# A window-attention block with a reordered first stage, split bias and sample transfers, keys two windows ahead, and dense TensorE products at the stage change

### What is the reference?

```python
B, C, H, W = 4, 128, 56, 56          # 8 heads of 16 channels, windows of 8 x 8, 49 windows
xn = group_norm(x)
q = conv1x1(xn, Wq, bq)
o = dwconv3x3(dwconv3x3(dwconv3x3(q, dw1, 2), dw2, 2), dw3, 2)   # per group of 64 channels
o = gelu(o / sqrt(1 + 1e-5) * gamma + beta)
off = tanh(conv1x1(o, off_w)) * [1/H, 1/W] * 2                   # 784 sample points per window
samp = bilinear(xn, off + grid)                                  # C x 49 windows x 784 samples
k, v = conv1x1(samp, Wk, bk), conv1x1(samp, Wv, bv)
attn = softmax(wq * C**-0.5 @ k + posembed_bias)                 # 64 queries x 784 keys, per head and window
x = x + conv1x1(attn @ v, Wp, bp)
t = tokens(x)
t = t + attention(layer_norm(t)); t = t + top2_experts(layer_norm(t))
```

### What does the change do?

- First stage: the image arrives in seven pieces from two queues, with a semaphore for each; each small input has a semaphore of its own. ACT makes the 27 tap diagonals, in place of POOL, ahead of the square root, and loads function tables early. POOL no longer splits the queries: DVE takes both subtractions, five of the first kind between the first and the second convolution, the others behind the second. The store of the query parts moves into the next block.
- The rows of the patch table that lie beyond the image are filled by 14 transfers, not 32.
- The bias table (5408 KB) arrives in four transfers that ACT issues in the `sample` block.
- The samples leave in four stores of 144 per window and three of 72 from compact halves of the buffers. ACT issues the copies of the first three windows' samples; the last store waits for these copies. The weights for the windows are loaded after the second store.
- Keys are made two windows ahead, not three. ACT issues the six transfers of window 0's keys.
- PE runs two extra 512-column products at the end of `sample`, and eight ahead of the first window; no result of theirs is used. One exponential is run early on ACT.

```diff
-FULL = NS // STORE
-LEFT_OVER = NS - FULL * STORE
+FULL = 4
+ENDS, END_STORE = 3, 2 * SET
+SLACK = FULL * STORE + ENDS * END_STORE - NS
 OFFSETS = (SETS - 1) * SET + C
-STORES = FULL + 1
+STORED = ((0, 2, 4, 5), (1, 3, 6))
...
-                sp.dma_start(t[:, 0:FIRST * ROWT], d["x_win"][:, 0:FIRST * ROWT]).then_inc(x_in[0], DMA)
-                for dst, src in ((gmat, d["group_mean"]), (ident, d["identity"])):
-                    sp.dma_start(dst[:], src).then_inc(consts_in, DMA)
+                for i in range(0, WH, 2):
+                    sp.dma_start(t[:, cols_of(i)], d["x_win"][:, cols_of(i)]).then_inc(x_in[i], DMA)
+                    if i == 0:
+                        sp.dma_start(ident[:], d["identity"]).then_inc(ident_in, DMA)
+                sp.dma_start(gmat[:], d["group_mean"]).then_inc(gmat_in, DMA)
                 front.load(sp, d)
                 front.load_means(sp)
-                sp.wait_ge(third_part, BY_DVE)
-                sp.wait_ge(third_by_dve, WH - BY_DVE)
-                sp.dma_start(d["qw_parts"].rearrange("p c t -> c p t"), parts).then_inc(front.q_stored, DMA)
...
-                pool.wait_ge(params_in, PARAMS * DMA)
-                pool.wait_ge(consts_in, 2 * DMA)
-                for n in range(3):
-                    shape = [C, TAPS, C]
-                    pool.tensor_tensor(diagonals[:, n], ident[:].unsqueeze(1).to_broadcast(shape),
-                                       taps[:, n].unsqueeze(2).to_broadcast(shape), ALU.mult).then_inc(diag_ok, 1)
-                for i in range(WH):
-                    cols = slice(i * ROWT, (i + 1) * ROWT)
-                    pool.wait_ge(first_part, i + 1)
-                    pool.tensor_tensor(q_win[:, cols], q_win[:, cols], parts[:, 0, cols], ALU.subtract).then_inc(rest_ok, 1)
-                    if 0 < i <= BY_DVE:
-                        third(pool, i - 1, third_part)
...
+                def rest(i):
+                    dve.wait_ge(first_part, i + 1)
+                    dve.tensor_tensor(q_win[:, cols_of(i)], q_win[:, cols_of(i)], parts[:, 0, cols_of(i)], ALU.subtract).then_inc(rest_ok, 1)
+
+                def third(i):
+                    dve.wait_ge(second_part, i + 1)
+                    dve.tensor_tensor(parts[:, 2, cols_of(i)], q_win[:, cols_of(i)], parts[:, 1, cols_of(i)],
+                                      ALU.subtract).then_inc(front.third_part, 1)
...
+                for i in range(EARLY):
+                    rest(i)
                 dve.wait_ge(conv_mm, 2)
                 dve.tensor_copy(c2[:, 1:, 1:], conv_ps(RS // 2, RS // 2)).then_inc(conv_out, 1)
-                for i in range(BY_DVE, WH):
-                    third(dve, i, third_by_dve)
+                for i in range(EARLY, WH):
+                    rest(i)
+                for i in range(WH):
+                    third(i)
...
-                act.dma_start(t[:, FIRST * ROWT:], d["x_win"][:, FIRST * ROWT:]).then_inc(x_in[1], DMA)
-                for dst, src in ((wq[:], d["wq_t"]), (small[:, 0:1], d["bq"]), (small[:, 1:2], d["gamma"]),
-                                 (small[:, 2:3], d["beta"]), (taps[:], d["conv_taps"])):
+                for i in range(1, WH, 2):
+                    act.dma_start(t[:, cols_of(i)], d["x_win"][:, cols_of(i)]).then_inc(x_in[i], DMA)
+                    if i == 1:
+                        act.dma_start(taps[:], d["conv_taps"]).then_inc(taps_in, DMA)
+                act.dma_start(wq[:], d["wq_t"]).then_inc(wq_in, DMA)
+                for dst, src in ((small[:, 0:1], d["bq"]), (small[:, 1:2], d["gamma"]), (small[:, 2:3], d["beta"])):
                     act.dma_start(dst, src).then_inc(params_in, DMA)
-                act.dma_start(kept.bias[:], d["bias_table"]).then_inc(kept.bias_in, DMA)
+
+                act.wait_ge(ones_set, 1)
+                act.activation(func_sets[:, 0:1], ones[:, 0:1], ACT.Sqrt)
+                act.wait_ge(ident_in, DMA)
+                act.wait_ge(taps_in, DMA)
+                for n in range(3):
+                    for tap in range(TAPS):
+                        last = act.activation(diagonals[:, n, tap], ident[:], ACT.Copy, scale=taps[:, n, tap:tap + 1])
+                    last.then_inc(diag_ok, 1)
                 act.wait_ge(dve_done, TO_VAR)
                 act.activation(std[:], var[:], ACT.Sqrt).then_inc(gn_sqrt, 1)
+
+                act.activation(func_sets[:, 1:2], ones[:, 0:1], ACT.Gelu)
...
+                def second(i):
+                    act.wait_ge(rest_ok, i + 1)
+                    act.activation(parts[:, 1, cols_of(i)], q_win[:, cols_of(i)], ACT.Copy).then_inc(second_part, 1)
+
+                for i in range(EARLY):
+                    second(i)
...
-                pe.wait_ge(consts_in, 2 * DMA)
+                pe.wait_ge(gmat_in, DMA)
...
-                pe.wait_ge(params_in, PARAMS * DMA)
+                pe.wait_ge(wq_in, DMA)
                 for wy in range(WH):
                     pe.wait_ge(x_normed, wy + 1)
-                    pe.matmul(qps[:, wy, 0:ROWT], wq[:], xn[:, wy * ROWT:(wy + 1) * ROWT], start=True, stop=True).then_inc(q_mm, 1)
...
-        yield from ((0, slice(32 * r, 32 * r + 3 * SC), slice(0, SHOTS)) for r in range(RS // (SHOTS * SC)))
-        for s in [RS - 1, *range(0, NS, RS)]:
-            q, i = divmod(s, SET)
-            r, k, j = i // (SHOTS * SC), i // SC % SHOTS, i % SC
-            step = SC if s == RS - 1 else 3 * SC
-            first = 32 * r + j + (step if s == 0 else 0)
-            yield q, slice(first, 32 * r + j + 2 * step + 1, step), slice(k, k + 1)
-
-    def patch_count(self, i):
-
-        return DMA * (1 + sum(self.piece_of(q) == i for q, _, _ in self.beyond()))
...
+        for r in range(RS // (SHOTS * SC)):
+            yield slice(32 * r, 32 * r + 3 * SC), slice(0, SHOTS)
+        shot, row = self.place(RS - 1)
+        yield slice(row, row + 2 * SC + 1, SC), slice(shot, shot + 1)
+        period = SET // math.gcd(SET, RS)
+        apart = period * RS // SET * SHOTS
+        for first in range(period):
+            shot, row = self.place(RS * first)
+            last = max(self.place(s)[0] for s in range(RS * first, NS, RS * period))
+            if first == 0:
+
+                yield slice(row + 3 * SC, row + 6 * SC + 1, 3 * SC), slice(shot, shot + 1)
+                shot += apart
+            yield slice(row, row + 6 * SC + 1, 3 * SC), slice(shot, last + 1, apart)
+
+    def place(self, s):
+
+        q, i = divmod(s, SET)
+        return SHOTS * q + i // SC % SHOTS, 32 * (i // (SHOTS * SC)) + i % SC
...
+        for i in range(self.PIECES):
+            sp.wait_ge(self.patch_in[i], DMA)
+        shots_of = self.patch[:].rearrange("p q k c -> p (q k) c")
+        for rows, shots in self.beyond():
+            n, count = len(range(C)[rows]), len(range(SETS * SHOTS)[shots])
+            sp.dma_start(shots_of[rows, shots], self.mean_rows[0:n].unsqueeze(1).to_broadcast([n, count, C])).then_inc(self.means_in, DMA)
...
+        BIAS_AT = (0, 2, PER + 1)
...
+        halves = [out_sb[0].rearrange("p w s -> p (w s)")[:, 0:NW * END_STORE], out_sb[0].rearrange("p w s -> p (w s)")[:, NW * END_STORE:],
+                  out_sb[1].rearrange("p w s -> p (w s)")[:, 0:NW * END_STORE]]
+        end_sb = [half.rearrange("p (w s) -> p w s", w=NW) for half in halves]
...
-                kept.load_for_windows(sp, d)
-                for u in range(STORES):
-                    sets = min(PER * (u + 1), SETS)
+                sp.wait_ge(front.third_part, WH)
+                sp.dma_start(d["qw_parts"].rearrange("p c t -> c p t"), front.q_parts[:]).then_inc(front.q_stored, DMA)
+                def wait_copied(sets):
+
                     sp.wait_ge(act_out, 2 * sets)
                     sp.wait_ge(dve_out, 2 * sets)
-                    count = STORE if u < FULL else LEFT_OVER
-                    sp.dma_start(kept.samp[:, 0:kept.DIRECT, STORE * u:STORE * u + count], out_sb[u % 2][:, 0:kept.DIRECT, 0:count]).then_inc(
-                        direct[u % 2], DMA)
-                    sp.dma_start(d["samples"][u] if u < FULL else d["samples_end"], out_sb[u % 2][:, :, 0:count]).then_inc(stored[u % 2], DMA)
+
+                for u in range(FULL):
+                    wait_copied(PER * (u + 1))
+                    sp.dma_start(d["samples"][u], out_sb[u % 2][:]).then_inc(stored[u % 2], DMA)
+                    if u == 1:
+                        kept.load_for_windows(sp, d)
+                for e in range(ENDS):
+                    wait_copied(PER * FULL + 2 * (e + 1))
+                    if e == ENDS - 1:
+                        sp.wait_ge(direct[0], DMA * len(STORED[0]))
+                        sp.wait_ge(direct[1], DMA * len(STORED[1]))
+                    sp.dma_start(d["samples_end"][e], end_sb[e]).then_inc(stored[e // 2], DMA)
...
+                def keep_warm(count):
+
+                    for i in range(count):
```

(99 more changed lines are left out.)

53 lines of the change are left out of this document (25 added, 28 removed).

### What did one profiled run look like?

The page is one execution under the profiler, slowest core; times in us unless marked ns, Lnnn a source line. Parts: engine busy times, 40 slices in busy tenths (PEclk is TensorE's granted clock), DMA queues, the critical chain, the costliest instruction groups (busy, mean ns, idle before and its releaser), DMA issues. The chain is left out here.

```text
span 1358.2 us, 27783 instructions; the slowest of 8 cores (1347.4 to 1358.2 us)
## 1 busy us (share of the span) xinstructions
PE 1248.7 (92%) x10686; PEld 707.9 (52%) x10686; DVE 979.8 (72%) x1925; ACT 816.8 (60%) x1409; POOL 216.9 (16%) x267
## 2 busy tenths in 40 slices
PE   4399589999999999999788899999999999999999
PEld 2377357777777777777451233333333333323444
DVE  4388367877778787877347798888989788724663
ACT  3367367776667676677350266666666766777542
POOL 4222232323232232321124000000000000000000
PEclk9699689999999999999796599999999999989999
DMA  8437897676776766663044000000000000001000
GB/s 279 156 143 296 261 218 186 170 181 164 179 176 175 179 173 169 173 171 99 16 127 149 0 1 7 1 7 3 5 7 1 19 1 19 4 3 31 6 7 12
DMA packets 114694, 134.97 MB, mean 99 GB/s; under 512 B 24488, under 2 KB 112087, under 8 KB 113151
## 3 DMA queue, kind: packets, MB, share of 16 engines
q1 hardware_dynamic: 113554, 126.89, 34.3%
q10 hardware_dynamic: 1008, 6.31, 1.4%
HBM read 41.15 MB, written 24.49 MB: 48 GB/s over the span
## 5 line engine op out<-in xcount | busy, mean ns | idle before, releaser
L1660 DVE TENSOR_REDUCE maxima_of_parts<-max_ps 128x1 f32<-128x448 f32 x686 | 383.8, 617 | 51.5 <-PE max_ps L1518 44.6
L1716 ACT ACTIVATE weights<-s_ps 128x768 f32<-128x768 f32 (+1 forms) x400 | 308.9, 823 | 147.1 <-PE s_ps L1533 146.5
L1518 PE MATMUL max_ps<-k_stack,q_stack 96*128 96x448 bf16 (+1 forms) x728 | 237.1, 378 | 3.0 <-DVE maxima_of_parts L1660 2.9
L998 DVE CUSTOM_DVE_ANT_1 minus_logits<-logits_ps,bias_table 128x784 f32<-128x784 f32 x196 | 189.4, 967 | 36.4 <-PE logits_ps L874 36.4
L1103 ACT ACTIVATE probs<-minus_logits,minus_max 128x784 f32<-128x784 f32 x196 | 185.2, 945 | 49.4 <-DVE minus_max L998 49.4
L1533 PE MATMUL s_ps<-q_stack,k_stack 99*128 99x384 bf16 (+1 forms) x800 | 197.8, 334 | 6.6 <-ACT weights L1716 5.7
L764 DVE COPY probs_turned<-turned_ps 128x512 f32<-128x512 f32 x196 | 135.6, 692 | 68.5 <-PE turned_ps L898 68.5
L1546 PE MATMUL sums_ps<-weights,values 128*32 128x384 f32 (+1 forms) x1600 | 175.7, 511 | 0.7 <-ACT weights L1716 0.3
L898 PE MATMUL turned_ps<-identity_w,probs 128*128 128x128 f32 x1176 | 163.6, 275 | 1.2 <-ACT probs L1103 0.9
L1518 PEld LDWEIGHTS max_ps<-k_stack,q_stack 96*128 96x128 bf16 (+1 forms) x728 | 66.6, 97 | 170.1 <-DVE maxima_of_parts L1660 133.1
L898 PEld LDWEIGHTS turned_ps<-identity_w,probs 128*128 128x128 f32 x1176 | 133.8, 141 | 26.9 <-issue 18.3
(11 more groups left out here) (220 smaller groups left out, 1414.6 us busy)
## 6 DMA issues: line engine op xcount, KB each, us to landing
k_window_stack<-k_window_parts SPq DMA_DIRECT2D x294, 196.0 KB, 4.0
samp<-scratch_samples SPq DMA_DIRECT2D x46, 360.0 KB, 3.2
scratch_samples<-samples_sb SPq DMA_DIRECT2D x3, 3528.0 KB, 12.3
scratch_samples<-parts_then_samples SPq DMA_DIRECT2D x2, 3528.0 KB, 11.8
bias_table<-in_bias_table ACTq DMA_DIRECT2D x1, 5408.0 KB, 32.0
q_window_stack<-scratch_qw_parts SPq DMA_DIRECT2D x42, 112.0 KB, 3.6
k_stack<-w SPq DMA_DIRECT2D x42, 112.0 KB, 2.3
patch<-in_patches SPq DMA_DIRECT2D x3, 1152.0 KB
```

Source lines behind the costliest of these rows:

```text
L998: dve.tensor_tensor_reduce(out=logit[:, g].rearrange("p (h r c) -> p h r c", h=2, c=RS), in0=wide_bank("logits", n, g)[:, :, 0:HS].rearran ...
L1518: last = pe.matmul(bank[size * place_of:size * place_of + size, 0:ROWT], qs[u][0:KD, j, first:first + size], ks[u][0:KD, j, keys], start=T ...
L1660: dve.tensor_reduce(most[:, half, i, kc:kc + 1], bank[:, 0:ROWT], AX.X, ALU.max).then_inc(max_out, 1)
L1716: act.activation(prob[:, k % RING, :, 0:width], sps[s % 2][:, :, 0:width], ACT.Exp, scale=float(HC ** -0.5)).then_inc(weights_ok, 1)
```

### How fast was the old version?

| | before |
|---|---|
| median of three runs | 1355.54 us |
| the profiled execution, its own time | 1360.08 us |
| its span on the slowest core (core 0) | 1358.2 us |
| spans of the eight cores | 1347.4 to 1358.2 us |
| mean granted TensorE clock on core 0 | 0.947 |
| busy over the span: PE, DVE, ACT, POOL | 92%, 72%, 60%, 16% |
| `prepare` (first offset product at) | 0 to 63.3 us |
| `sample` (last transfer issued at) | 63.3 to 151.6 us |
| first window product, last stacked keys issued | 156.2 us, 625.4 us |
| PE busy and clock, 145 to 150, 150 to 155, 165 to 170 us | 2.64 of 5 at 0.52, 0 at 0.50, 0 at 0.57 |
| PE busy and clock, 340 to 600 us | 260.00 of 260 at 1.00 |

### What did the forecast say?

PE was taken to bound the steady windows at full clock, leaving gains in the first stage and stage change. Terms -17 + 2 - 3 - 3 - 3 + 1 = -23 us gave 1332.5 us, range 1319 to 1344.

### What happened to the run time?

About level: a run takes 0.35% more time than it did.

Over twenty timed runs the changed kernel took a median of 1361.66 us, the kernel before 1355.49 us; the ratio is 1.0035 with a 95% interval of 1.0019 to 1.0052. That is a third of a per cent slower, where 1332.5 us had been forecast.

The account below looks back on a forecast made before the run.

Parts of the forecast that it names:

- full clock in the windows: Steady windows: PE busy without a gap at full clock, 260.00 of 260 us, so time is won elsewhere.
- First stage, forecast 17 us: First stage: the next block starts at 46 us instead of 63.3, 17 us earlier.
- forecast near 42: First stage: fourteen mean-row transfers, started some 8 us earlier because the bias is gone, end near 42 us.
- a saving of 7 us: First stage: the DVE convolution, 904 ns apiece beside a busy POOL, takes about half without it, saving some 7 us.
- DVE's trailing subtractions: First stage: extra subtractions hide behind PE's second convolution, but three or four microseconds of them trail.
- Sampling, and the change from sampling to windows, forecast 4 us net: Sampling adds 2 us; the first key product and window 0's key stacking each win 3 us.
- 2 forecast: Sampling: ACT issues seven copies and four bias pieces at about 0.6 us, adding 2 us.
- 3 forecast: Stage change: small contiguous store pieces replace a large strided store, so the first key product starts 3 us earlier.
- the next 3 us: Stage change: window 0's key stacking no longer queues behind SyncE's query issues, 3 us towards the first logits.
- The eight products as a help, forecast 3 us: Stage change: eight dense products fill PE's idle 9 us and raise the clock sooner, winning 3 us.
- Keys two windows ahead, forecast 1 us lost: Windows: a stack issued by 335.2 lands near 339, its window starting near 341, just in time; 1 us added.
- The strongest way to a slower time: Windows: keys about 1 us late in each of 49 windows cost 49 us, near 1381 us; slower by over 1%: 0.04.

Follow-up runs that it names:

- a variant: The changed kernel with only the two products at the end of sampling using one repeated column, run beside the unchanged changed kernel: 1338.6 us in one comparable execution.
- one variant: The changed kernel with the eight products using one column repeated 512 times, run beside the unchanged changed kernel: 0.9875 of the kernel before.
- six runs: Changed kernel without eight products 0.9876, without two 0.9895, eight with repeated column 0.9865, two with repeated column 0.9858, twelve without two 0.9845; kernel before plus eight 1.0000.
- the control: The changed kernel unchanged, run on one chip beside both repeated-column kernels: 1339.2 and 1339.4 us, 0.9876 of the kernel before.
- three later profiles: Same-chip profiles of the changed kernel unchanged (0.9876 of the kernel before), with the eight products' column repeated (0.9875), and with the two products' column repeated (1338.6 us).

### Why was the prediction wrong?

**The main cause.** With its clock up, the changed kernel wins some 17 of the forecast 23 us; in the twenty timed runs it then lost that gain to the granted clock of TensorE. In their profile the granted clock of four of the eight cores fell to 0.81 of full at the eight dense products ahead of the first window and came back for good only 160 us later, with 7 to 10 us at half clock in between; by their spans 82 of 136 cores of these executions fared so. In 100 us of steady windows, with PE busy throughout, such a core made 976 products against 1135 on a core at 1.00. The stretch from the first to the last logits of the windows took 498.7 us instead of 475.7, which is 23 us; the whole span was 1357 us instead of 1333. As the time is that of the slowest of eight cores, and every execution had at least one such core, 1361.66 us came out and not the forecast 1332.5.

**The same kernel without the long stretch.** Run again later beside the kernel before, the very same kernel took 1339.2 and 1339.4 us in two of four executions, 0.9876 (0.9857 to 0.9896) of the kernel before, inside the forecast range of 1319 to 1344. There the clock fell to 0.81 as well, at the same products on two cores, but for 4.8 and 6.1 us. What decides how long it stays is open: on which chip the twenty runs were made is not known, so the chip and its condition at the time are not told apart.

**The step that failed.** The prediction took full clock in the windows for granted, because the trace of before showed 260.00 us of 260 busy at 1.00, and booked the eight dense products as a gain of 3 us through a clock that rises sooner. A loss of granted clock stood at nothing in its sum, and no rival in it allowed a clock between half and full; it cost 23 us. The sum had two smaller misses, both at the change from sampling to windows, told below: without the long stretch at 0.81 the kernel, at 1339.3 us, is still 6.8 us above the forecast. The Trainium skill, in "TensorE: Matmul & The Clock Gate", Part 1, names this level: a peak-current limiter takes a die to 13/16 of the clock when its cores run dense matmuls together, and depends on the data. 13/16 is 0.8125, and the traces show 0.81. The page has the whole die go down and stay down while the load lasts. In the first profile of the changed kernel one die did have all four cores down; but in the profile of the later run cores 6 and 7 were down while core 5 of their die ran its eight products at 1.00, and one of the timed executions had two cores of a die at 1356 us and the other two at 1333 and 1342. The end after 160.2 to 160.3 us on each of four cores, with PE busy without a gap on both sides of it (100.00 of 100 us before, 36.00 of 36 behind), does not go by the load either. Here the measurement decides.

**What is shown and what is argued on the cause of that fall.** Shown by position: in the long form it begins inside the eight products on all four cores, in the short form inside them or, on one core of a variant, 0.15 us behind; the kernel before has it on no core of its profile. It is not bound to them alone, as in one variant two cores met it for 3.1 us behind the query products of the first stage too. Not shown: that leaving out the extra products keeps the clock up where the fall is long. Without the eight products the kernel took 0.9876 (0.9853 to 0.9900) of before, without the two at the end of the sampling 0.9895 (0.9861 to 0.9928), but on a chip on which the changed kernel itself was not run; and where it was run again it shows no long stretch at all. That the changing data of the products is needed for the level was my second theory; it fell, as a kernel whose eight products repeat one column showed the short form on all eight cores. Whether the long form needs it is open.

**First stage, forecast 17 us.** The forecast put the start of the sampling on the slowest core at 46 us instead of 63.3. By the medians of the eight cores it is 17 us earlier (58.2 to 41.2 us), on the slowest 21 us (63.3 to 42.2), so that the size agrees by the medians and was too small where it was worked out. The reasons held. With POOL out of the way the 16 convolution steps of DVE take 5.88 us instead of 14.47, where a saving of 7 us was forecast. The fourteen transfers of mean rows end at 38.9 us, forecast near 42, instead of 62.4 for 32 of them. DVE's trailing subtractions, forecast at three or four microseconds, take 3.92 us and end last, 0.3 us before the next block begins. "Advanced Engine Details and Errata" of the Trainium skill, under VectorE Performance Modes, says that VectorE's second SBUF port is shared with GpSimd, and that GpSimd's instructions and those of VectorE's two-port modes block each other. The fall from 904 to 368 ns a step fits that, but no run here took POOL's work away alone, and none shows in which mode these steps run.

**Sampling, and the change from sampling to windows, forecast 4 us net.** They gave nothing: from the first offset product, which opens the sampling, to the first logits it was 109.3 us on the slowest core before, and it is 109.3 us after on a core with its clock at 1.00. The sampling grew by 3.0 us (from 85.4 to 88.4 us) against 2 forecast, and the time from its end to the first key product, the two extra products included, shrank by 3.1 us against 3 forecast. What failed is the next 3 us, from the first keys to the first logits: 16.4 us as before. The six transfers of the first window's keys left SyncE's queue and were all issued 7.0 us after the first key product, not 11.9 us after it as before; that part of the reasoning held. But they took 7.7 us to land by the median (those of the second window longer still), where at the same place they took 3.8 before. They shared the DMA engines with the last store, the queries and the next keys, at a share of 1.10 between 138 and 148 us against 0.91 at that place before. The wait moved from the issuing queue to the transfers themselves; which of the others slowed them no run shows.

**The eight products as a help, forecast 3 us.** Added alone to the kernel before, the eight products gave 1.0000 (0.9989 to 1.0011); and the changed kernel without them stands at 0.9876 of before, as it does with them where its clock stays up. On a core of the changed kernel they end at 143.1 us, the first logits come at 149.5, and in between, at 146.4 us, the clock falls to half. In the 15 us behind the first logits the cores spent 6.5 us at half clock by the median with the eight products and 7.1 us without them. From the first to the last logits it was 475.4 us by the median of the cores at 1.00, 476.8 before and 476.0 in the kernel without the eight: of the 1.4 us gained, 0.8 come without them. With twelve products ahead of the first window, and without the two, four of eight cores did not fall to half clock, with 0 to 2.3 us idle behind the twelve, and needed 473.4 to 474.1 us; the other four, with 3.2 to 4.0 us idle, fell and needed 474.8 to 475.7. The idle time behind the products is not all of it: in the kernel before with the eight added it was 1.2 us on core 0, and the clock fell to half 2.2 us behind the first logits.

**Keys two windows ahead, forecast 1 us lost.** Nothing was lost: with a clock at 1.00 no product waited for a key stack between 200 and 600 us. The strongest way to a slower time that was named, keys one microsecond late in each of 49 windows, did not happen.

### What carries over to other kernels?

In a program on all cores, a granted clock of 1.00 in the trace of before is no promise for a kernel that is denser: look at each core's span and clock by itself, since a gain can be whole on some cores and gone on the one that counts. Products that only keep PE warm can help only where the clock then stays up until the real work runs steadily: behind eight of them it fell to half in both kernels and nothing was won; behind twelve it stayed up on four of eight cores, which needed one or two microseconds less for the windows than the other four, too little to show in the kernel's time. And run the unchanged kernel beside every experiment on the same chip: six runs seemed to confirm a cause until the control took the same time.

### What did the runs show of the hardware that was not expected?

- A third level of the granted clock, 0.81 of 2.4 GHz, entered in the middle of a burst of dense 512-column f32 products that ran at 1.00. From its start to its last end it was 160.2 to 160.3 us on four cores of one profile, with 7 to 10 us at 0.50 in between, and 2.8 to 8.1 us (on three cores it came back for 0.7 to 2.1 us) on 16 cores of three later profiles.
- It does not always take a whole die: two cores of a die were granted 0.81 during their eight products while a third ran its own at 1.00.
- The first two windows' transfers of keys from SBUF to SBUF took 9.2 us to land by the median instead of 4.0, while two queues and a store of 1764 KB shared the DMA engines at 227 GB/s and a share of 1.10.
